# Order of gate evictions, sums and output groups, and a centred last tile, in an eight-core SSM and expert layer

### Which function is being tuned?

```python
x = _layernorm(x + ssm(x))                      # "x1" in the kernel
q = x @ W_q.T                                   # keys: 4 heads, 2 x 64
# top 8 of each half, sums of pairs, top 8 of 64 pairs, softmax
w = silu(einsum(x, down_embed[indices]) * softmax(scores))
experts = einsum(w, up_embed[indices])          # 4096 experts, 1024 wide
dense = silu(x @ W_up.T) @ W_down               # 4096 inner
x = _layernorm(x + dense + experts)
```

### Which lines change?

Four places change. (1) On ScalarE the eviction of the gates of tile (2,3) comes before the SiLUs 6 and 7 instead of behind them. (2) On VectorE the second mask product of tile (1,2) comes before the sum of tile 5 instead of behind it. (3) `pe_out` is cut into a dense and an expert half; the first two output groups run dense 0, dense 1, experts 0, experts 1. (4) The last tile: VectorE subtracts the mean from the first 448 columns while GpSimd computes the power, ScalarE multiplies these columns by it, and VectorE subtracts and multiplies the other 576 in one operation. Before, VectorE computed -mean times scale first, and both engines then took 512 columns each.

```diff
+LASTC = 448
@@ sync_all
-        sp.dma_start(out_h[(NT - 1) * 128:NT * 128, 512:1024], acc[NT - 1][:, 512:1024]).then_inc(s_out_sp, 16)
+        sp.dma_start(out_h[(NT - 1) * 128:NT * 128, LASTC:D], acc[NT - 1][:, LASTC:D]).then_inc(s_out_sp, 16)
@@
     def pe_out(t, n, k):
+        pe_out_dense(t, n, k)
+        pe_out_experts(t, n, k)
+
+    def pe_out_dense(t, n, k):
         tt, h = out_order(n)[k]
         idx = n * 8 + k
         bank = ps[4 + idx % 3]
         if n % NCH == 0:
             t.wait_ge(s_wd[h], 16 * PARTS * (n // NCH + 1))
-            t.wait_ge(s_we[h], 16 * PARTS * (n // NCH + 1))
...
+    def pe_out_experts(t, n, k):
+        tt, h = out_order(n)[k]
+        bank = ps[4 + (n * 8 + k) % 3]
+        if n % NCH == 0:
+            t.wait_ge(s_we[h], 16 * PARTS * (n // NCH + 1))
         t.wait_ge(s_sT[(4 * n + tt) % 6], 16 * ((4 * n + tt) // 6 + 1))
@@ tensor_all
         pe_up(t, 1, 2)
-        pe_out(t, 0, 0)
-        pe_out(t, 0, 1)
+        pe_out_dense(t, 0, 0)
+        pe_out_dense(t, 0, 1)
+        pe_out_experts(t, 0, 0)
+        pe_out_experts(t, 0, 1)
         pe_up(t, 1, 3)
@@ act_fin
+        if i == NT - 1:
+            a = acc[i][:, 0:LASTC]
+            sc.wait_ge(s_ln2, 16)
+            sc.wait_ge(s_root2, 4)
+            sc.activation(a, a, AF.Copy, scale=s[:, 6:7]).then_inc(s_fin, 1)
+            return
...
-        a = acc[i] if i < NT - 1 else acc[i][:, 0:512]
-        sc.activation(a, a, AF.Identity, bias=s[:, 7:8], scale=s[:, 6:7]).then_inc(s_fin, 1)
+        sc.activation(acc[i], acc[i], AF.Identity, bias=s[:, 7:8], scale=s[:, 6:7]).then_inc(s_fin, 1)
@@ scalar_all
         act_x1(sc, 6)
         act_x1(sc, 7)
+        act_gev(sc, 2, 3)
         act_silu(sc, 6)
         act_silu(sc, 7)
-        act_gev(sc, 2, 3)
         act_gev(sc, 3, 0)
@@
-        sc.dma_start(out_h[(NT - 1) * 128:NT * 128, 0:512], acc[NT - 1][:, 0:512]).then_inc(s_out_act, 16)
+        sc.dma_start(out_h[(NT - 1) * 128:NT * 128, 0:LASTC], acc[NT - 1][:, 0:LASTC]).then_inc(s_out_act, 16)
@@ dve_last
+        a = acc[NT - 1]
...
         v.tensor_scalar(s[:, 14:15], s[:, 13:14], EPS, None, ALU.add).then_inc(s_ln2, 1)
+        v.tensor_scalar(a[:, 0:LASTC], a[:, 0:LASTC], s[:, 12:13], None, ALU.subtract).then_inc(s_ln2, 1)
         v.wait_ge(s_root2, 4)
-        v.tensor_scalar(s[:, 7:8], s[:, 12:13], s[:, 6:7], -1.0, ALU.mult, ALU.mult).then_inc(s_ln2, 1)
-        v.wait_ge(s_ln2, 16)
-        v.tensor_scalar(acc[NT - 1][:, 512:1024], acc[NT - 1][:, 512:1024], s[:, 6:7], s[:, 7:8],
-                        ALU.mult, ALU.add).then_inc(s_last, 1)
+        v.tensor_scalar(a[:, LASTC:D], a[:, LASTC:D], s[:, 12:13], s[:, 6:7],
+                        ALU.subtract, ALU.mult).then_inc(s_last, 1)
@@ vector_all
         dve_first(v, 1, 2)
+        dve_second(v, 1, 2)
         dve_sum(v, 5)
-        dve_second(v, 1, 2)
         dve_arg(v, 1, 2)
```

### What does the profiler show before the change?

The page is one execution under the profiler, slowest core; times in us unless marked ns, Lnnn a source line. Parts: engine busy times, 40 slices in busy tenths (PEclk is TensorE's granted clock), DMA queues, the critical chain, the costliest instruction groups (busy, mean ns, idle before and its releaser), DMA issues.

```text
span 1168.7 us, 16680 instructions; the slowest of 8 cores (1164.9 to 1168.7 us)
## 1 busy us (share of the span) xinstructions
PE 1153.9 (99%) x5476; PEld 525.9 (45%) x5476; DVE 988.6 (85%) x1072; ACT 608.7 (52%) x667; POOL 233.9 (20%) x343
## 2 busy tenths in 40 slices
PE   9999999999999899999999999999999999999997
PEld 4444444444444344444444444444444444444443
DVE  4556689989999999999999797887979797979775
ACT  7005577898855544454534352535353435758572
POOL 5003332275000001130000101100000130737350
PEclk9999999999999899999999999999999999999999
DMA  9999422289922128798223558913136796233123
GB/s 158 168 173 188 100 93 82 76 205 208 180 54 70 42 44 153 144 131 144 51 73 81 94 105 127 180 38 81 36 89 91 127 139 140 56 89 100 46 91 117
DMA packets 117011, 127.56 MB, mean 109 GB/s; under 512 B 72640, under 2 KB 73024, under 8 KB 115264
## 3 DMA queue, kind: packets, MB, share of 16 engines
q0 software_dynamic: 22752, 54.31, 28.8%
q1 hardware_dynamic: 93744, 71.65, 26.2%
q10 hardware_dynamic: 432, 0.55, 0.2%
HBM read 141.97 MB, written 16.78 MB: 136 GB/s over the span
## 4 chain that ended last, share of the span: by engine, by line
PE 88%; DVE 6%; DMA 3%; issue 3%; ACT 1%; DVEq 0%; POOL 0%; ACTq 0%; SPq 0%; POOLq 0%
PE ps L661 18%; PE ps L657 18%; PE ps L638 17%; PE ps L622 16%; PE ps L543 5%; PE ps L490 5%; PE ps L565 4%; PE ps L558 4%; DMA arena<-arena 1%; DMA x1t_h<-arena 1%; PE ps L606 1%; DVE arena L1255 1%; DMA arena<-u_pre 1%; DVE arena L1237 1%; DVE arena L1235 1%
## 5 line engine op out<-in xcount | busy, mean ns | idle before, releaser
L919 ACT ACTIVATE arena<-arena 128x4096 bf16<-128x4096 bf16 x64 | 231.3, 3614 | 229.5 <-DVE arena L1333 229.5
L661 PE MATMUL ps<-arena 128*128 128x512 bf16 x1024 | 241.9, 379 | 1.4 <-DMA arena<-arena 1.4
L657 PE MATMUL ps<-arena 128*128 128x512 bf16 x1024 | 241.9, 379 | 0.0
L622 PE MATMUL ps<-arena 128*128 128x512 bf16 x1024 | 230.7, 382 | 3.8 <-ACT arena L915 3.4
L638 PE MATMUL ps<-arena 128*128 128x512 bf16 x1024 | 226.2, 379 | 0.0
L622 PEld LDWEIGHTS ps<-arena 128*128 128x128 bf16 x1024 | 100.2, 98 | 129.1 <-issue 12.5
L661 PEld LDWEIGHTS ps<-arena 128*128 128x128 bf16 x1024 | 100.1, 98 | 122.5 <-issue 1.9
L657 PEld LDWEIGHTS ps<-arena 128*128 128x128 bf16 x1024 | 100.2, 98 | 120.8
L638 PEld LDWEIGHTS ps<-arena 128*128 128x128 bf16 x1024 | 100.2, 98 | 120.8
L1333 DVE TENSOR_TENSOR arena<-arena 128x4096 bf16<-128x4096 bf16 x64 | 146.4, 2287 | 2.9 <-DVE arena L1325 0.5
L1318 DVE TENSOR_TENSOR arena<-arena 128x4096 bf16<-128x4096 bf16 x64 | 146.3, 2286 | 2.4
(11 more groups left out here) (120 smaller groups left out, 933.1 us busy)
## 6 DMA issues: line engine op xcount, KB each, us to landing
arena<-x1t_h SPq DMA_DIRECT2D x16, 1024.0 KB, 6.5
arena<-xy_h SPq DMA_DIRECT2D x64, 256.0 KB, 3.0
arena<-det POOLq DMA_DIRECT2D x32, 256.0 KB, 6.1
arena<-u_tok SPq DMA_DIRECT2D x16, 512.0 KB, 4.1
arena<-wupt POOLq DMA_DIRECT2D x32, 256.0 KB, 8.6
arena<-wdnt POOLq DMA_DIRECT2D x32, 256.0 KB, 10.7
arena<-uem POOLq DMA_DIRECT2D x32, 256.0 KB, 14.8
out<-arena POOLq DMA_DIRECT2D x10, 512.0 KB, 3.0
```

What stands on the lines that cost most here:

```text
L622: m = t.matmul(ps[h][:], x1T[n % 2][:, tt * D + kc * 128: tt * D + (kc + 1) * 128], half(wg, h)[:, kc * 512:(kc + 1) * 512], start=(kc == ...
L657: t.matmul(bank[:], hs_block(n, ic)[:, tt * 128:(tt + 1) * 128], half(wd, h)[:, ic * 512:(ic + 1) * 512], start=(ic == 0), stop=False)
L661: m = t.matmul(bank[:], sT[(4 * n + tt) % 6][:, ec * 128:(ec + 1) * 128], half(we, h)[:, ec * 512:(ec + 1) * 512], start=False, stop=(ec = ...
L919: sc.activation(mw[q % 2], mw[q % 2], AF.Silu, scale=1.0 / XS).then_inc(s_silu, 1)
```

### What were the times without the change?

| what | before |
|---|---|
| median of 3 runs (lowest) | 1169.86 us (1169.31) |
| profiled execution: its time, span of its slowest core (4) | 1170.29 us, 1168.7 us |
| TensorE / VectorE / ScalarE / GpSimd busy on core 4 | 1153.9 / 988.6 / 608.7 / 233.9 us |
| spans of cores 0 to 7 | 1166.2, 1166.1, 1167.9, 1166.3, 1168.7, 1164.9, 1166.2, 1165.0 us |
| granted TensorE clock of cores 0 to 7 | 0.999, 0.997, 0.997, 0.997, 0.996, 0.999, 0.998, 0.999 |
| gate product waiting for its eviction, on cores 0, 2, 4 and 5, longest | 3.0 us on each |
| expert half of an output group waiting for a DMA, cores 0 / 2 / 4 | 0.6 / 1.4 / 1.4 us |
| window 560 to 600 us of core 4: TensorE / VectorE busy | 40.00 / 37.94 us |

### Faster or slower?

Run time stayed within half a per cent, down by 0.44%.

| what | before | after |
|---|---|---|
| median | 1169.86 us | 1164.68 us |
| ratio to the kernel before, 95% interval | | 0.9956 [0.9944, 0.9968] |
| profiled execution: time, slowest span | 1170.29, 1168.7 us | 1164.58, 1163.0 us |
| TensorE / VectorE busy on the slowest core | 1153.9 / 988.6 us | 1150.4 / 988.8 us |
| spans of cores 0 to 7 | 1166.2, 1166.1, 1167.9, 1166.3, 1168.7, 1164.9, 1166.2, 1165.0 us | 1163.0, 1161.8, 1163.0, 1162.2, 1162.3, 1163.0, 1162.7, 1162.0 us |

The kernel is 0.44% faster, about 5 us.

What follows compares the result with a forecast made beforehand. TensorE sets the pace, busy 1153.9 of 1168.7 us. Gains left core 4 at 1161.0 and core 0, ending last, at 1162.2: 6.5 us less, so 1169.86 becomes 1163.4; predicted 1163.5 us, range 1160.5 to 1168.0.

Steps and rivals of the forecast that it cites:

- the main cause: Before the gate product after tile (2,3): moving that tile's eviction ahead of the seventh SiLU ends TensorE's 3.02 us wait; gain 3.0 us.
- The low clock behind the pause: Sixteen matmuls after the eviction wait, 6.48 us against 3.62: up to 2.9 us more on core 4, little on core 0.
- core 0 saves only 4 us and ends last: Whole kernel: core 0 loses about 4.0 us, to 1162.2, and ends after core 4, which loses up to 7.7, to 1161.0.
- What was given back: TensorE some 5 us further ahead of VectorE may meet an accumulator bank or transpose not yet ready; a microsecond at most.
- the chain of repeated pauses: Slower side: denser schedule meets waits repeatedly, each with a low-clock stretch; four cost some 24 us, about 1187; over 2% slower: 0.01.
- The order of the sum on VectorE: Second mask product before the sum: takes a 2.1 us wait from VectorE and keeps it closer behind a faster TensorE.
- The split of the first two output groups: Output group 0's expert half waits 1.42 us for a transpose; group 1's dense half fills it: 1.4 us core 4, 0.6 core 0.
- The last tile: Tail behind the last matmul: the -mean multiplication and handover go, ScalarE's part shrinks from 0.81 to about 0.7 us; gain 0.4 us.

### Why was the prediction right?

The forecast was 1163.5 us in a range of 1160.5 to 1168.0, within 2% of the time before; the measured time is 1164.68 us, a ratio of 0.9956 [0.9944, 0.9968]. The direction and the main cause hold: the time fell because the eviction that TensorE had waited 3.02 us for no longer stands behind two SiLUs. Most of the smaller terms were too large.

**The main cause: an eviction queued behind work that it did not need.** ScalarE works in program order. The gates of tile (2,3) were in their bank at 371.3 us, but their eviction stood behind two SiLUs, of which the second had to wait for VectorE until 385.64. TensorE then paused 3.02 us on every core, and only the move of this eviction takes the pause away; with the other three parts alone it is still 2.43 us. With it alone, the kernel took 0.9974 [0.9964, 0.9984] of the time before; with everything but it, 0.9992 [0.9981, 1.0002], against 0.9956 and 0.9964 in two measurements of the whole change. The mean span of the eight cores, which scatters less than the slowest one, fell from 1166.5 to 1163.6 us with the eviction alone, to 1165.1 with everything but it and to 1162.4 and 1162.7 with the whole change: about three quarters of the gain are the eviction's, and the other parts are not worth nothing. In the full trace the eviction ends at 370.78 us and the next gate product starts without a gap at 385.46.

**The low clock behind the pause: right, but not a property of a core.** The prediction took up to 2.9 us more for core 4, whose sixteen matmuls took 6.48 instead of 3.62 us, and said that core 0, at clock 0.999, should have little of it and would end last. The link to the pause is shown: with a pause of 3.02 or 2.43 us, 5 of 8 cores had slow matmuls behind it in each of two profiled kernels; in six profiled executions without that pause, none of 48 cores had them near 390 us; and a core that waited 2.35 us elsewhere, for an exponential at 283 us, took 3.31 instead of 1.89 us for its next eight matmuls. Waits of 0.6 and 1.2 us at 412 us, and of 1.4 us at 317 us, were followed by matmuls at full clock. The granted clock is one of two levels, 2.4 or 1.2 GHz. The Trainium skill (page "TensorE: Matmul & The Clock Gate", section "What's actually happening") has it follow how busy TensorE was just before; these rows agree. But which cores are hit changes from execution to execution: with the eviction put back, core 0 was one of the five and core 4 was not, and in 31 further executions of the kernel before both cores had mean clocks from 0.995 or 0.996 up to 0.999. So "core 0 saves only 4 us and ends last" read a property of one execution as one of the core; in the profile after, cores 0, 2 and 5 end together at 1163.0 us. On average a core lost 1.18 us to it in the profile of the kernel before.

**What was given back: right in size, only half right in place.** The forecast allowed a microsecond at most for a TensorE further ahead of VectorE that meets an accumulator bank or a transpose not yet ready, and took only 0.1 us of it into the time. No accumulator bank was late. On every core there is a new wait of 0.58 us at 412 us, for a hidden block's SiLU that stands behind a gate tile's SiLU, a place that the forecast did not name. The transposes that it did name were late at 493 us on some cores: 0.59 us at most in the first profile of the change, 1.17 us on the slowest core in the second, whose median was 1166.07 us. Full clock followed all of these waits, so the chain of repeated pauses, priced at 1187 us, did not form.

**The order of the sum on VectorE: its size was wrong.** The prediction noted a 2.1 us wait taken from VectorE. The wait is gone, but it was 2.1 us only on the two cores where the transpose came 1.4 us late; on the four cores without a late transpose it was 0.5 us. VectorE gains about that much against TensorE: with the order put back, TensorE's wait near 412 us grows from 0.59 to 1.19 us and the mean span by 0.7 to 1.0 us. So the new order lowers a wait of TensorE that the earlier eviction opens. That shows in the trace and the mean span; the time of the slowest core, 0.9968 [0.9953, 0.9984] of that before, does not tell it from the whole change.

**The split of the first two output groups: the wait was real, the gain is not measurable.** The forecast gained 1.4 us on core 4 and 0.6 us on core 0, read from one execution. On these two cores the wait is gone and the time up to the last store is shorter by it. With the two groups put back the kernel took 0.9957 [0.9943, 0.9972] of the time before, as the whole change does; in that execution a transposed tile landed late on one core only, by 0.39 us, and this core then did not wait at 412 us. Which cores have a late transpose changes with the execution, so the term belongs to no core.

**The last tile: half of the 0.4 us.** The store is issued 0.39 us earlier after the last addition, but the end follows it 2.97 us later instead of 2.77 (means of eight cores), so 0.2 us remain. The term counted up to the issue and took the time behind it as fixed.

**Why the time is 1.2 us over the forecast.** On the eight cores the spans after, 1161.8 to 1163.0 us, lie closer together than before (1164.9 to 1168.7), as the uneven low clock and the late transposes at 317 us are gone. The forecast had 1162.2 us for the last core, 0.8 us less than the 1163.0 measured. The 0.6 us wait and the 0.2 us behind the last store make up these 0.8 us; the other 0.4 us lie between the span and the time, which were 1.6 us apart in the profiled executions, where the forecast had taken 1.2.

### What carries over to other kernels?

When an engine that runs in program order holds a short operation that frees a buffer, place it ahead of any operation that waits for a third engine, and price it by the pause it ends plus the low clock that may follow. On eight cores read the pause and the slow matmuls core by core and in more than one execution: a pause that is the same on all cores is the schedule's and can be counted, while late transposes and low-clock stretches change core, so count their mean over the cores and not what the slowest core of one execution shows. A wait filled with other work is worth what the chain behind it gains, not its length.

### What did the runs show of the hardware?

- A TensorE pause of 2.35 to 3.02 us was followed by matmuls at a low clock on some cores and not on others in the same execution, at a cost of 1.5 to 2.9 us each; the pauses of 0.6 and 1.2 us near 412 us, and those of 1.4 us near 317 us, cost only themselves.
- The transposes that TensorE needs at 317 us and at 493 us landed in time on some cores and 0.3 to 1.4 us late on others of the same execution. In the kernel before, four cores waited at 317 us (0, 2, 4 and 7); with the eviction alone, where the order there is the same, it was cores 4 and 6.
- GpSimd's power of one column took 0.62 us in the five profiled executions where VectorE's subtraction of 448 columns ran beside it (for 0.22 us in the rows of the last tile), and 0.55 us in the three where it did not.
